# An adaLN block on one core: loops written out, loads and ScalarE work in another order, low halves of q and k on VectorE

**Profiler page.** The page is one execution under the profiler, slowest core; times in us unless marked ns, Lnnn a source line. Parts: engine busy times, 40 slices in busy tenths (PEclk is TensorE's granted clock), DMA queues, the critical chain, the costliest instruction groups (busy, mean ns, idle before and its releaser), DMA issues. The chain is left out here.

```text
span 936.0 us, 18400 instructions
## 1 busy us (share of the span) xinstructions
PE 789.8 (84%) x4020; PEld 348.7 (37%) x4020; DVE 818.7 (87%) x2146; ACT 659.2 (70%) x1283; POOL 667.9 (71%) x689
## 2 busy tenths in 40 slices
PE   3545888889988988988988988987679999999996
PEld 1222222323323332332322323321245565556664
DVE  2799899989988988988988988998589999999983
ACT  3341699989998998998998898985544454444441
POOL 2357687988987987987987987682366666666662
PEclk9876899999999999999999999997999999999999
DMA  8886212122122132122122112120022212211210
GB/s 298 273 273 188 64 35 80 59 85 74 53 93 71 36 101 77 42 97 70 55 97 68 57 62 71 55 85 13 6 74 60 61 49 84 70 60 37 90 40 23
DMA packets 58235, 76.90 MB, mean 82 GB/s; under 512 B 8168, under 2 KB 48752, under 8 KB 58176
## 3 DMA queue, kind: packets, MB, share of 16 engines
q1 hardware_dynamic: 53120, 63.74, 22.3%
q10 hardware_dynamic: 5056, 12.59, 3.8%
HBM read 58.08 MB, written 17.97 MB: 81 GB/s over the span
## 5 line engine op out<-in xcount | busy, mean ns | idle before, releaser
L1354 DVE CUSTOM_DVE_ANT_0 PS<-PS,arena 128x512 f32<-128x512 f32 x512 | 342.7, 708 | 2.9 <-PE PS L1728 2.5
L1728 PE MATMUL PS<-KS,QS 112*128 112x512 f16 x512 | 198.0, 394 | 49.3 <-DMA KS<-qk_d 25.5
L1047 ACT ACTIVATE PT<-PT 128x512 f32<-128x512 f32 (+1 forms) x288 | 206.4, 719 | 11.0 <-DVE PT L1380 9.8
L1380 DVE TENSOR_TENSOR PT<-PS,arena 128x512 f32<-128x512 f32 x224 | 153.5, 687 | 45.4 <-PE PS L1765 32.7
L1765 PE MATMUL PS<-QS,KS 114*128 114x512 f16 x512 | 165.5, 386 | 22.4 <-ACT PM L1055 10.8
L697 POOL TENSOR_TENSOR PT<-PT,arena 128x512 f32<-128x512 f32 x120 | 151.8, 1273 | 23.6 <-ACT PT L1055 23.4
L1782 PE MATMUL PS<-PT,Vc 128*32 128x512 f32 x768 | 139.1, 615 | 23.7 <-ACT OT L1044 13.6
L697 POOL TENSOR_TENSOR PM<-PM,arena 128x512 f32<-128x512 f32 x120 | 150.5, 1271 | 9.1 <-ACT PM L1055 9.1
L1860 PE MATMUL PS<-WGU,Vn 128*128 128x512 f16 (+1 forms) x576 | 126.0, 365 | 5.2 <-DVE arena L1564 2.9
L1728 PEld LDWEIGHTS PS<-KS,QS 112*128 112x128 f16 x512 | 49.6, 97 | 204.1 <-DVE mx L1354 92.2
L1901 PE MATMUL PS<-WDN,arena 128*128 128x256 f32 (+1 forms) x384 | 100.7, 392 | 1.9 <-ACT arena L1157 1.9
(11 more groups left out here) (174 smaller groups left out, 1357.7 us busy)
## 6 DMA issues: line engine op xcount, KB each, us to landing
qk_d<-QHL SPq DMA_DIRECT2D x32, 256.0 KB, 2.1
QS<-qk_d SPq DMA_DIRECT2D x64, 128.0 KB, 2.7
KS<-qk_d SPq DMA_DIRECT2D x64, 128.0 KB, 2.7
arena<-rows_h ACTq DMA_DIRECT2D x4, 1792.0 KB, 11.6
X<-x SPq DMA_DIRECT2D x8, 512.0 KB, 3.6
MODL<-mod_d SPq DMA_DIRECT2D x16, 256.0 KB, 3.6
wraw<-x SPq DMA_DIRECT2D x8, 512.0 KB, 3.6
x_d<-wraw SPq DMA_DIRECT2D x8, 512.0 KB, 2.9
```

What stands on the lines that cost most here:

```text
L1047: nc.scalar.activation(p, p, ACT.Exp).then_inc(done, 1)
L1354: nc.vector.tensor_tensor_reduce(out=score_bank(N_S * g + t), in0=score_bank(N_S * g + t), in1=G[:, HG * g + t // QT, x0:x0 + S][:, ::-1], ...
L1380: nc.vector.tensor_tensor(PT[:, u % 2, o, :], psT[:, o, :], H32[:, HG * g + OUTER[o], y0:y0 + S][:, ::-1], ALU.add)\
L1728: nc.tensor.matmul(score_bank(N_S * g + t), QS[0:ROWS_S, h, P * qt:P * (qt + 1)], KS[0:ROWS_S, h, :], start=True, stop=True).then_inc(s_re ...
```

**Timings so far.**

| what | us |
|---|---|
| three runs | 940.26, 942.03 (median), 944.14 |
| the profiled execution | 938.07 |
| its span in the trace | 936.0 |
| busy in the span: TensorE, VectorE, Pool, ScalarE | 789.8, 818.7, 667.9, 659.2 |
| low halves on Pool (line 671, 32 times) | 39.4 |
| stores of q and k halves (256 KB), from issue to landing | 2.1 |

**Computes.**

```python
mod = (silu(c) @ wmod).reshape(B, 6, 1, D)          # sa, ca, ga, sb, cb, gb
h = layernorm(x) * (1 + ca) + sa
# attention, H = 16 heads of 16
xn = layernorm(h) * gamma + beta
tok_k, tok_q, tok_v = split(xn @ w_tok.T)
attn = (tok_q tok_k^T + pos_q pos_k^T) / scale + bias(relative position)
x = x + ga * softmax(attn) @ tok_v
# feed-forward, INNER = 704, every product of FP4-rounded operands
h = layernorm(x) * (1 + cb) + sb
x = x + gb * fp4_linear(silu(fp4_linear(h, w_gate)) * fp4_linear(h, w_up), w_down)
```

**Patch.** The loop instructions over windows (on all engines) and over batch rows in the feed-forward become loops of the program that writes the instructions, so that each iteration has its own instructions. The reads of group 0 of q and k are issued ahead of the load of the third group's maxima. Two of the four tiles of the second centring move from unit 17 to unit 2 of the next window. The copy of the attention outputs (`evac_out`) moves up in its unit. For batch rows 1 to 7 (the four groups of each) the low half is made by VectorE from PSUM in one operation, and ScalarE's `QF` copy and Pool's subtraction are left out; the first row keeps the old way.

```diff
--- before.py
+++ after.py
@@ -353,7 +353,7 @@
 
             for j in range(QT):
                 step(0, j, lambda d: j + d >= 0)
-            with eng.Fori(1, B - 1) as i:
+            for i in range(1, B - 1):
                 for j in range(QT):
                     step(i, j, lambda d: True)
             for j in range(QT):
@@ -385,7 +385,7 @@
 
             eng.wait_ge(ln_xhat, QT * B)
             eng.wait_ge(misc_ready, misc(B - 2, "m1") + 1)
-            eng.wait_ge(split_lo, NG * B)
+            eng.wait_ge(misc_free, misc(B - 2, "p3") + 1)
             eng.wait_ge(ln_h, QT * B)
 
         def split(b, g):
@@ -473,7 +473,10 @@
             def qk_out(b, g):
                 wait(sp, qk_loaded[g], 64 * b)
                 settled(sp)
-                sp.wait_ge(split_lo, split(b, g) + 1)
+                if b:
+                    sp.wait_ge(misc_free, misc(b - 1, f"p{g}") + 1)
+                else:
+                    sp.wait_ge(split_lo, g + 1)
                 settled(sp)
                 sp.dma_start(qk_d[g].rearrange("a s p n -> (s p) a n"), QHL[:, g % 2])\
                     .then_inc(split_stored[g % 2], 16)
@@ -568,9 +571,9 @@
                 sp.dma_start(GA, mod_d[b, 2 * D:3 * D].partition_broadcast(P)).then_inc(ga_loaded, 16)
                 if not last:
                     qk_out(b + 1, 0)
+                    qk_in(b + 1, 0)
                 m_in(b, 2)
                 if not last:
-                    qk_in(b + 1, 0)
                     qk_out(b + 1, 1)
                     qk_in(b + 1, 1)
                 m_in(b, 3)
@@ -585,7 +588,7 @@
             sp.wait_ge(mods_stored, 32)
             sp.wait_ge(su_ready, 20)
             sp_window(0, True, True, False)
-            with sp.Fori(1, B - 2) as b:
+            for b in range(1, B - 2):
                 sp_window(b, False, True, False)
             sp_window(B - 2, False, False, False)
             preparation_done(sp)
@@ -778,9 +781,6 @@
                 if u == 4 and not last:
                     for kc in range(KC):
                         x_low(kc, misc(b, f"xT{kc}"))
-                for what, k, g, idx in uses(b, u - 1, last):
-                    if what == "p":
-                        qk_low(k, g, idx)
                 if prep:
                     if u == 5:
                         rstd(2 * (b + 2), (ln_xn, QT * (b + 2)))
@@ -800,7 +800,7 @@
                 pool.wait_ge(h_loaded[g], 16)
             for u in range(4):
                 add_bias(0, u)
-            with pool.Fori(0, B - 2) as b:
+            for b in range(0, B - 2):
                 window(b, True)
             window(B - 2, False)
             def f_rstd(t):
@@ -960,8 +960,9 @@
                 else:
                     act.wait_ge(split_stored[g % 2], 16 * split_turn(b, g))
                 nc.scalar.activation(QHL[:, g % 2, 0], bank, ACT.Copy, scale=svec_down[:, 0:1]).then_inc(split_hi, 1)
-                wait(act, split_lo, split(b, g))
-                nc.scalar.activation(QF[:, :], bank, ACT.Copy, scale=svec_down[:, 0:1]).then_inc(misc_free, 1)
+                if bank is not psM:
+                    wait(act, split_lo, split(b, g))
+                    nc.scalar.activation(QF[:, :], bank, ACT.Copy, scale=svec_down[:, 0:1]).then_inc(misc_free, 1)
 
             def evac_v(b, n, idx, bank=psM):
                 act.wait_ge(misc_ready, idx + 1)
@@ -1063,6 +1064,8 @@
 
             def attend(b, u, last, prep=False):
                 nb, v, n = unit(b, u)
+                if u == 2 and 0 < b < B - 1:
+                    centre_in(Xn, 2 * b - 1, ALL[2:4], ln_xn)
                 for o in range(2):
                     if bias_on_pe(v, o):
                         act.wait_ge(st_outer[o], n + 1)
@@ -1070,6 +1073,8 @@
                     else:
                         act.wait_ge(biased_outer[o], biases_on_dve(nb, v, o))
                         exp_biased(PT[:, v % 2, o, :], exp_outer[o])
+                    if o == 1 and u >= QT and u % QT == 0:
+                        evac_out(b, u // QT - 1)
                     if not last or not late(b, u + 1):
                         copy_middle(*unit(b, u + 1)[0:2], o + 1)
                 if late(nb, v):
@@ -1077,8 +1082,6 @@
                 else:
                     act.wait_ge(biased_pool, 2 * n + 2)
                 exp_biased(middle(v % QT), exp_pool)
-                if u >= QT and u % QT == 0:
-                    evac_out(b, u // QT - 1)
                 if not last and UNITS - 2 <= u:
                     t = u - UNITS + 2
                     take_values(b + 1, t, misc(b, f"v{t // 2}"))
@@ -1096,7 +1099,7 @@
                         act.wait_ge(misc_ready, misc(b, "xT1") + 1)
                     centre_in(X, 2 * b, ALL[2 * (u - 6):][:2], ln_xhat)
                 if prep and u == 17:
-                    centre_in(Xn, 2 * b + 1, ALL, ln_xn)
+                    centre_in(Xn, 2 * b + 1, ALL[0:2], ln_xn)
 
             ALL = range(QT)
 
@@ -1109,7 +1112,7 @@
                 copy_middle(0, 0, j)
             for u in range(2):
                 attend(0, u, False)
-            with act.Fori(0, B - 2) as b:
+            for b in range(0, B - 2):
                 window(b, True)
             window(B - 2, False)
             def f_evac_xT(t, s):
@@ -1403,6 +1406,14 @@
                 nc.vector.tensor_tensor(dst, o[:, :, :, 0:DH], RL[:, :, :].unsqueeze(3).broadcast_to([P, QT, HG, DH]),
                                         ALU.mult).then_inc(misc_free, 1)
 
+            def qk_low(b, g):
+
+                dve.wait_ge(split_hi, split(b, g) + 1)
+                settled(dve)
+                nc.vector.scalar_tensor_tensor(out=QHL[:, g % 2, 1], in0=psM, scalar=svec_down[:, 0:1],
+                                               in1=QHL[:, g % 2, 0], op0=ALU.mult, op1=ALU.subtract)\
+                    .then_inc(misc_free, 1)
+
             def shift_of(b, second, centred):
 
                 n = 2 * (b + 2) + second
@@ -1422,6 +1433,8 @@
                 for what, k, g, idx in uses(b, u - 1, last) if u > 2 else ():
                     if what == "o":
                         divide(k, g, idx)
+                    if what == "p":
+                        qk_low(k, g)
                 if not bias_on_pe(v, 1):
                     add_bias(nb, v, 1)
                 if late(nb, v):
@@ -1446,7 +1459,7 @@
 
             for u in range(3):
                 attend(0, u, False, False)
-            with dve.Fori(0, B - 2) as b:
+            for b in range(0, B - 2):
                 window(b, True)
             window(B - 2, False)
             def f_stats(i, j):
@@ -1835,7 +1848,7 @@
             score_T(0, 0, 2)
             for u in range(2):
                 attend(0, u, False)
-            with pe.Fori(0, B - 1) as b:
+            for b in range(0, B - 1):
                 for u in range(2, UNITS + 2):
                     attend(b, u, False)
 
```

**Effect.** Run time went up by 3.5%.

The changed kernel takes 975.58 us (median of 4 runs, 974.48 to 981.71), the kernel before beside it 943.09 us: ratio 1.0347, 95% interval 1.0299 to 1.0396. It is slower by 32.5 us, where 936 us had been forecast. The profiled execution took 974.56 us, with a span of 972.7 us.

The account below looks back on a forecast made before the run. The prediction took VectorE as the limit in attention and TensorE in the second stage. Its sum was 942 - 12 - 13 - 10 - 4 + 19 + 14 = 936 us, range 918 to 953.

Parts of the forecast that it names:

- the sentence that ScalarE and Pool lose work but aren't the limit: Attention: both engines lose work as low halves move to VectorE; no time was counted for this.
- the engine with least room: Attention, about 100 to 640 us: VectorE 92.1 of 100 us busy, against ScalarE 91.6 and TensorE 89.0.
- 19 us of work: Attention, VectorE: 28 low halves added, each like a 0.69 us bias addition, 19.3 us.
- 14 us of waiting for the high half: Attention, VectorE: each low half waits in line for ScalarE's high half, 0.5 us a time, 14 us added.
- The 12.0 us of loop jumps on VectorE: Attention: idle before bias additions, read as the loop's jump back, about 2.4 us a time; goes with loops written out.
- 13 us (TensorE's waits for q and k): Attention, seven windows: score matmul's waits go, 13.0 us, as group 0's reads go out some 2 us sooner.
- 10 us of the rest: Attention: of the other 19.7 us VectorE waits for TensorE, 10 estimated gone through loop jumps, earlier output copy, absorbed delay.
- these terms: Attention savings: 12 us of loop jumps, 13 us of q and k waits, 10 us of other TensorE waits.
- the 4 us put down for it: Second stage, on TensorE, 226.1 of 236 us busy: unrolling gives at most 4 us of its 10 idle.
- The rival to the other side: Attention: high-half waits cost 0.7 us each, small TensorE waits stay; about 956 us; slower had chance 0.26.

Follow-up runs that it names:

- the orders alone: Changed kernel with the low halves made as before (ScalarE's copy, Pool's subtraction), loops, loads, centring and output copy as changed: 965.17 us, ratio 1.0182.

**Why the prediction was wrong.**

**The main cause.** The prediction was 936 us, the kernel took 975.6 us. The difference is one small operation that the change doesn't touch and the prediction doesn't name: VectorE's product of two 128x4 tensors (the shift of the layer norm), run twice a window, in units 6 and 17. Its 12 runs went from 4.4 to 47.7 us together, each held until Pool's row of operations had a gap. With the change left as it is and this operation rewritten to read one tensor and a scalar per partition, the kernel took 929.5 us, 1.6% under the 945.4 us of the kernel before beside it; with the operation left as it was and one wait added on Pool, so that no row of additions stood in its way, 929.0 us. These two edits work on different engines, and the end of the hold is what they share. With the low halves left on Pool and the rest of the change kept, the rewriting took the kernel from 965.2 to 935.2 us.

**The step that failed** is the sentence that ScalarE and Pool lose work but aren't the limit. It put at nothing what Pool's time does to VectorE. Where Pool stands in its program decides whether this operation meets a gap or a row of additions. In both of its units Pool makes a small 16x128 subtraction between two bias additions. In the kernel before, the operation began ahead of that subtraction, inside one addition or while Pool waited. In the changed kernel it began behind the start of it: inside the first of three additions in a row, or with four operations still to come. In the kernel before, in the changed one and in two kernels with one half of the change each, it began 24 times ahead of the subtraction and took 0.15 to 0.61 us, and 24 times behind its start and took 3.3 to 4.7 us. The low halves alone brought the hold on in unit 6 (3.3 us each), the rewritten loops and orders alone in unit 17 (4.7 us each); those kernels took 963.6 and 965.2 us. Which part of the orders does it in unit 17 (loops, loads, centring or output copy) was not tried.

The sentence is doubtful for ScalarE too. The forecast took VectorE for the engine with least room from one stretch, 300 to 400 us; in three of the five stretches between 100 and 600 us of the kernel before, ScalarE was the busier. The columns after the comma are the busy us of TensorE's matmuls, its weight loads, VectorE, ScalarE and Pool, each with its instructions:

```profile
200.00:300.00 100.00, 85.94 (x462) 31.36 (x463) 88.73 (x247) 90.40 (x163) 84.79 (x86) 1.00 0.23 71
...
400.00:500.00 100.00, 85.25 (x460) 31.43 (x457) 88.34 (x251) 90.86 (x162) 85.81 (x86) 1.00 0.25 78
500.00:600.00 100.00, 90.21 (x493) 33.26 (x491) 91.17 (x246) 92.25 (x166) 82.52 (x81) 1.00 0.20 63
```

**The mechanism.** Beside Pool's row of additions the form with two tensors from SBUF is held 3.3 to 4.7 us; the form with one column, one tensor and a scalar per partition takes 0.2 us an operation in the same place; VectorE's bias additions, with one input in PSUM, stay at 0.69 us. The Trainium skill, "SBUF — State Buffer", section "Who interferes with whom", gives a reason: VectorE's second SBUF port is the one that GpSimd uses, a VectorE instruction with two SBUF inputs contends with a GpSimd instruction that reads SBUF, and whichever comes second is blocked until the other is done. The traces agree that these operations meet. On the length they differ: the product was held over a whole row of Pool's operations, 3.28 us where one of them takes 1.27 us.

The set-up shows more, in the trace of every kernel alike. The same kind of operation on two 128x1408 tensors took 1.62 us twice, and 3.89 us where it began inside an operation of Pool that had 2.40 us to go: it ended 1.49 us after that one. So a hold needs neither the small shape nor a row of Pool's operations. In the changed kernel:

```profile
65.70 1.62 DVE L1292 SCALAR_TENSOR_TENSOR PT<-PT,wraw 128x1408 f32<-128x1408 f32 x1
...
71.22 3.96 POOL L726 TENSOR_TENSOR wraw<-PT 128x1408 f32<-128x1408 f32 x1
72.78 3.89 DVE L1292 SCALAR_TENSOR_TENSOR PT<-PT,WDN 128x1408 f32<-128x1408 f32 x1
```

But one tensor and a scalar per partition are not enough by themselves. The centring of a 128x256 tile in the set-up has that form, and it took 1.24 us and not 0.40 us where it began inside a subtraction of Pool that had 1.09 us to go. What spared the 128x1 columns was not tried, and that the shared port is what holds the product is argued, not shown.

**The low halves: mis-sized.** They were put at 19 us of work and 14 us of waiting for the high half, 33 us in the sum. They measured 21.0 and 18.2 us, so each part was a little low. But as a net cost the term was wrong: with the product rewritten, the kernel with the low halves on VectorE took 929.5 us and the one with them on Pool 935.2 us. The same move took a copy from ScalarE and a subtraction from Pool, and VectorE then waited about 34 us less for scores (9.5 instead of 43.7 us). Which of the two removals brings the scores sooner was not separated. Work on the fullest engine was added up as if its waits would stay.

**The savings.** The 12.0 us of loop jumps on VectorE went, as forecast: with the loops kept and only the low halves moved, 12.4 us of them were still there. Of the 32.7 us that VectorE waited for scores before its bias additions, 13 us (TensorE's waits for q and k) and 10 us of the rest were put down as saved by the loops, loads and orders. The size was about right, since 12.0 us were left, but the cause was another. With only the low halves moved, 10.6 us were left, and TensorE's waits for q and k in the windows had all but vanished (0.6 us) with the loads in their old order. With the loops, loads and orders changed, the product rewritten and the low halves left on Pool, 31.7 us stayed: TensorE's waits for q and k in the windows were gone, but it waited 14.3 us in 7 times for the maxima, whose load now stands behind these reads. That kernel gained about 10 us (935.2 beside 945.4 us), where these terms had promised 35 us in attention. So without the hold the sum would have come near (929.5 us) by luck, because two wrong terms offset each other: the low halves cost nothing, and the loads and orders gave little beyond the 12 us. The feed-forward gained 0.7 us (270.8 to 270.1), not the 4 us put down for it.

**The rival to the other side** was 956 us, from dearer waits for the high half and small waits that stay. The kernel was slower for another reason, and by 20 us more.

**What to carry to other kernels.**

Look for small VectorE operations that read two tensors from SBUF while Pool works: their cost depends on where Pool stands in its program, and a change that merely shifts the engines against each other can turn 0.4 us into 4 us. Two cures worked here: single columns with a scalar per partition, and a wait on Pool for the operation. The first is no general rule, as the 128x256 operation of the set-up was held in that form; an operand in PSUM was not tried for this operation. When a stage slows and its fullest engine is busier with fewer operations, compare mean durations by line first: a held operation is booked as busy.

**What the runs showed of the hardware.**

In the changed kernel the held operation of VectorE was not let in between operations of Pool that follow each other without a gap: it was held over three (3.28 us) and over four (4.66 us), and got in at a gap of 0.09 us. This is no fixed rule. In unit 6 of the kernel before it got in as a single addition ended (0.59 us), although the small subtraction followed without a visible gap, and in the same place it did so with the orders alone (0.36 us). In unit 17 of the changed kernel it began inside that subtraction and did not get in after it. Why is open.

TensorE's granted clock, as a share of its upper level of 2.4 GHz, fell with the hold. From the first to the last bias addition it was 0.99 before, 0.96 in the changed kernel, where TensorE's matmuls waited 2.92 us behind the hold in unit 6 and 4.14 us in unit 17, and 0.99 again with the product rewritten. For the same work TensorE was busy 487.7, 507.7 and 495.7 us in that stretch. This may be part of what the hold costs, and of why taking 41 us from the operation (47.7 to 6.8 us) gave 46 us (975.6 to 929.5); the two were not separated.
